# Products combined and inverted in PSUM, a head's end spread over steps, loads asked for in another order

**Profile.** How to read it: one execution, slowest core, us unless ns; L and a number is a source line. 1 busy time by engine, 2 the same in 40 slices (tenths; PEclk the granted TensorE clock), 3 DMA queues, 4 the chain that set the end, 5 groups by cost and what they waited for, 6 DMA issues and landing times.

```text
span 3879.9 us, 47345 instructions; the slowest of 8 cores (3841.6 to 3879.9 us)
## 1 busy us (share of the span) xinstructions
PE 3585.9 (92%) x16336; PEld 1598.8 (41%) x16336; DVE 2155.4 (56%) x2440; ACT 997.2 (26%) x1105; POOL 1496.4 (39%) x1389
## 2 busy tenths in 40 slices
PE   4799989999999999899999999999999998899999
PEld 2344433444434444344444444444444443344444
DVE  3438768778778778500020288778777778200001
ACT  3221133333334433200000134333434333000000
POOL 1114454555555555311111255555555554211111
PEclk8779999999999999999999999999999999999999
DMA  8333275676666666586766666666766665866665
GB/s 207 98 75 73 62 181 152 176 187 160 164 169 179 179 168 164 166 268 187 223 185 183 179 170 176 171 171 156 184 167 169 172 156 145 298 184 185 182 181 148
DMA packets 274841, 659.65 MB, mean 170 GB/s; under 512 B 33072, under 2 KB 76080, under 8 KB 270128
## 3 DMA queue, kind: packets, MB, share of 16 engines
q0 software_dynamic: 190560, 516.00, 51.7%
q1 hardware_dynamic: 84048, 140.62, 10.8%
HBM read 409.08 MB, written 58.72 MB: 121 GB/s over the span
## 4 chain that ended last, share of the span: by engine, by line
PE 69%; DVE 12%; issue 8%; DMA 5%; ACT 4%; POOL 1%; DVEq 0%; ACTq 0%; POOLq 0%; SPq 0%
PE ps_f L104 42%; PE ps_s L104 6%; PE ps_av L104 5%; PE ps_k L104 4%; PE ps_f L108 4%; ACT expT L736 3%; PE ps_s L108 2%; PE ps_av L108 2%; DVE usum L602 2%; DVE th L565 2%; DMA ring<-wd 2%; DMA wab<-wu 2%; PE ps_m L104 2%; DVE acc L700 2%; DMA x_t<-x_nat 1%
## 5 line engine op out<-in xcount | busy, mean ns | idle before, releaser
L104 PE MATMUL ps_f<-xop,wab 128*128 128x512 bf16 x6272 | 1579.8, 382 | 80.4 <-DVE usum L602 56.0
L104 PEld LDWEIGHTS ps_f<-xop,wab 128*128 128x128 bf16 x6272 | 612.4, 98 | 851.2 <-issue 139.8
L736 ACT ACTIVATE expT<-ps_s,bias,isq_sb 128x1024 bf16<-128x1024 f32 x512 | 615.5, 1202 | 752.7 <-PE ps_s L108 702.7
L828 DVE SCALAR_TENSOR_TENSOR out_sb<-ps_f,sd_sb,xT_sb 128x512 f32<-128x512 f32 x64 | 48.0, 751 | 1005.5 <-PE ps_s L108 463.1
L104 PE MATMUL ps_f<-fuse_a,ring 128*128 128x512 bf16 x1920 | 444.1, 384 | 21.0 <-DMA ring<-wd 21.0
L104 PE MATMUL ps_f<-fuse_b,ring 128*128 128x512 bf16 x1920 | 435.3, 379 | 0.0
L244 POOL DMA_DIRECT2D ring<-wd x256 | 135.6, 532 | 728.1 <-PE ps_f L108 529.8
L753 POOL TENSOR_TENSOR acc<-expT 128x1024 f32<-128x1024 bf16 x64 | 136.9, 2139 | 576.9 <-ACT expT L736 402.9
L108 PE MATMUL ps_f<-xop,wab 128*128 128x512 bf16 x896 | 341.9, 382 | 0.0
L753 POOL TENSOR_TENSOR acc<-acc,expT 128x1024 f32<-128x1024 f32 x128 | 285.8, 2233 | 67.1 <-ACT expT L736 61.9
L276 POOL TENSOR_TENSOR wab<-wab 128x1024 bf16<-128x1024 bf16 x128 | 293.0, 2289 | 13.8 <-DMA wab<-wg 7.6
(11 more groups left out here) (108 smaller groups left out, 4148.8 us busy)
## 6 DMA issues: line engine op xcount, KB each, us to landing
wab<-wg POOLq DMA_DIRECT2D x320, 512.0 KB, 4.8
wab<-wu POOLq DMA_DIRECT2D x320, 512.0 KB, 5.3
ring<-wd POOLq DMA_DIRECT2D x256, 512.0 KB, 3.6
ring<-wo POOLq DMA_DIRECT2D x64, 512.0 KB, 5.4
x_t<-x_nat SPq DMA_DIRECT2D x16, 1024.0 KB, 8.5
f_scr<-fst SPq DMA_DIRECT2D x128, 128.0 KB, 1.7
xT_sb<-xT SPq DMA_DIRECT2D x64, 256.0 KB, 3.3
fuse_b<-f_scr SPq DMA_DIRECT2D x8, 2048.0 KB, 37.4
```

Source lines behind the costliest of these rows:

```text
L104: streams["t"].append(lambda t, o=out, l=lhsT, r=rhs, a=start, z=stop: t.matmul(o, l, r, start=a, stop=z, skip_group_check=True))
L736: e = op("s", lambda s, kk=k, gg=g, rr=r, tt=t: s.activation(expT[:, kk, :], ps_s[:], AF.Exp, bias=bias[:, gg, rr, tt:tt + 1], scale=isq_s ...
```

**Old kernel.**

| what | value |
|---|---|
| time, median of 3 (range) | 3865.64 us (3858.46 to 3865.91) |
| the profiled execution's own time | 3881.47 us |
| its span, slowest core (all cores) | 3879.9 us (3841.6 to 3879.9) |
| TensorE matmuls busy | 3585.9 us, 92% |
| VectorE busy | 2155.4 us, 56% |
| ScalarE busy | 997.2 us, 26% |
| GpSimd busy | 1496.4 us, 39% |
| the chain that ended last | TensorE 69%, VectorE 12%, issue 8%, DMA 5%, ScalarE 4% |
| reciprocal on VectorE | 64 times, 3347 ns each |

**Reference program.**

```python
# x: [8, 2048, 2048]; 16 query heads, 4 key/value heads of 128; FFN 2048 -> 8192 -> 2048, int8 weights
def attn(x, W_q, W_k, W_v, W_o):
    Q = (x @ W_q).reshape(b, s, 16, 128).transpose(0, 2, 1, 3)
    K = (x @ W_k).reshape(b, s, 4, 128).transpose(0, 2, 1, 3)
    V = (x @ W_v).reshape(b, s, 4, 128).transpose(0, 2, 1, 3)
    Qr, Kr = rope(Q), rope(tile(K, 4))
    weights = softmax(einsum('bhqd,bhkd->bhqk', Qr, Kr) / 128 ** 0.5)
    return einsum('bhqk,bhkd->bhqd', weights, tile(V, 4)).transpose(0, 2, 1, 3).reshape(b, s, d) @ W_o

def ffn(x, w_gate, w_up, w_down, s_gate, s_up, s_down):
    gate = silu((x @ w_gate) * s_gate)
    up = (x @ w_up) * s_up
    return ((gate * up) @ w_down) * s_down

xn = layernorm(x)          # no weights, eps 1e-5
return x + attn(xn, ...) + ffn(xn, ...)
```

**Modification.** Units of `from_u` (pieces 0 and 3) subtract or add `usum` in the PSUM bank itself instead of into the SBUF buffers `cbuf`; the bank is free only after the result is used, and the tanh of those pieces is queued on ScalarE one product later. The reciprocal of a head's sum is written back to `ps_m`. The end of a head, before in three steps (at 1, 3 and 5 of the next head), is five calls at steps 1, 2, 3, 5 and 7, and alternate heads sum in two buffers. All of attention (262 steps) lies inside the gate/up stage, starting after 56 matmuls of a pass instead of 28. The ring's first blocks are requested in the last unit; attention's outputs and the second half of the fuse values are fetched in ten pieces over the first down projection. In the prologue V's weights and the later blocks are requested after row tiles 7 and 11, the keys of two token tiles come before the first V rows, and transposes and statistics stand in another order. The first unit's weights are requested from query head 12 on instead of 13.

```diff
@@ -23,7 +23,8 @@
 IC = 64
 NP = 2
 RING = 7
-LEAD = 28
+LEAD = 56
...
         usum = [place("usum%d" % p, [128, TS], F32, a_r[p] + 58 * KB) for p in range(NP)]
-        cbuf = [[place("cbuf%d_%d" % (p, i), [128, TS], F32, a_r[p] + 60 * KB + 2 * KB * i) for i in range(2)]
-                for p in range(NP)]
         fuse_a = [place("fuse_a%d" % p, [128, IC, TS], BF16, a_r[1 - p]) for p in range(NP)]
...
-        acc = place("acc", [128, 2 * TS], F32, a_sm)
+        acc_0 = place("acc_0", [128, 2 * TS], F32, a_sm)
+        acc_1 = [place("acc_1%d" % p, [128, 2 * TS], F32, a_r[p] + 60 * KB) for p in range(NP)]
         acc2 = place("acc2", [128, 2 * TS], F32, a_sm + 4 * KB)
         hi = place("hi", [128, TS], BF16, a_sm + 8 * KB)
         lo = place("lo", [128, TS], BF16, a_sm + 9 * KB)
-        rb = place("rb", [128, TS], F32, a_sm + 8 * KB)
         av_sb = place("av_sb", [128, TS], F32, a_sm + 10 * KB)
         ao = [place("ao%d" % i, [128, TS], BF16, a_sm + 12 * KB + KB * i) for i in range(2)]
...
             load_x(i)
-        for dst, src in ((sg_sb, sgd), (su_sb, sud), (sd_sb, sdd)):
-            scales = dma("y", l_const, lambda y, d=dst, s=src: y.dma_start(d[:], s))
...
+        proj = Blocks([wkd[g] for g in range(G)] + [wqd[h] for h in range(H)], 1, [[]] * RING)
         proj.request(3)
-        wv_loaded = dma("g", l_wv, lambda g: g.dma_start(wv_sb[:], wvd))
-        proj.request(RING - 1)
         st6_free = [None] * 2
@@ -442,46 +437,70 @@
                     vscr[:, :, tc, :], vst[vb][:].rearrange("p (g d) -> p g d", g=G)))
                 return done
+            def keys(t, g):
+                done = rotated(g, t, kscr[g][:, t * TS:t * TS + TS], kmaxs[:, g, t:t + 1])
+                if t == NT - 1:
+                    proj.release(g, done)
+
+            def ln_pair(i):
+
+                ready = ln_scale(i // 2 % 2, 0, 2, st6_free[1])
+                for k in (i, i + 1):
+                    ln_apply(k, ready)
+                    if k + 4 < 16:
+                        load_x(k + 4)
+
+            load_cs(0)
             for i in range(4):
                 stats = ln_stats(i)
+                if i:
+                    ln_transpose(i - 1, ("s", "v"))
                 ln_apply(i, ln_scale(i // 2 % 2, i % 2, 1, stats))
-                if i == 0:
-                    load_cs(0)
                 load_x(i + 4)
-                if i:
-                    ln_transpose(i - 1, ("s", "s"))
             ln_transpose(3, ("s", "v"))
+            load_cs(1)
+
+
+            for g in range(G):
+                keys(0, g)
+                ln_stats(4 + g)
+                if g % 2:
+                    ln_pair(3 + g)
+                if g >= 2:
+                    ln_transpose(2 + g, ("s", "s"))
+            wait("g", x_loaded[7])
+            wv_loaded = dma("g", l_wv, lambda g: g.dma_start(wv_sb[:], wvd))
+            for i in (6, 7):
+                ln_transpose(i, ("s", "v"))
+            for dst, src in ((sg_sb, sgd), (su_sb, sud), (sd_sb, sdd)):
+                scales = dma("y", l_const, lambda y, d=dst, s=src: y.dma_start(d[:], s))
+            for g in range(G):
+                keys(1, g)
+            load_cs(2)
+            load_cs(3)
+
+            for t, groups in ((2, [(v_rows, 0, k) for k in range(4)] + [(v_rows, 1, k) for k in range(4)]),
+                              (3, [(keys, 2, k) for k in range(4)] + [(v_rows, 2, k) for k in range(4)])):
+                for j, (what, *which) in enumerate(groups):
+                    what(*which)
+                    if j < 4:
+                        ln_stats(4 * t + j)
+                        if j % 2:
+                            ln_pair(4 * t + j - 1)
+                    if 3 <= j <= 6:
+                        ln_transpose(4 * t + j - 3, ("s", "s"))
+                    if t == 2 and j == 3:
+                        wait("g", x_loaded[11])
+                        proj.request(RING - 1)
+            for g in range(G):
+                keys(3, g)
+            for k in range(G):
+                v_last = v_rows(3, k)
             wait("v", scales)
             op("v", lambda v: v.tensor_scalar_mul(sgh[:], sg_sb[:], 0.5))
             wait("v", (done_by["v"], done_by["v"].n))
             scale_tables = op("v", lambda v: v.tensor_mul(sgu[:], sgh[:], su_sb[:]))
             wait("v", scale_tables)
-
-            def ln_part(i0, j):
-
-                if j < 4:
-                    stats = ln_stats(i0 + j)
-                    if j % 2:
-                        ready = ln_scale((i0 + j) // 2 % 2, 0, 2, stats)
-                        for k in (i0 + j - 1, i0 + j):
-                            ln_apply(k, ready)
-                            if k + 4 < 16:
-                                load_x(k + 4)
-                if 3 <= j <= 6:
-                    ln_transpose(i0 + j - 3, ("v", "s"))
-
...
-        def gate_up(p, pair_ready):
+        def gate_up(p, pair_ready, blocks):
             wait("t", *pair_ready)
-            X, U, m2, cb = xop[p], usum[p], m2c[p], cbuf[p]
...
@@ -543,8 +561,9 @@
                     mm(ps_f[bank][:], w[:, slot, d, :], X[:, x, d, :], start and d == 0, False)
                     yield
                 done = mm_last(ps_f[bank][:], w[:, slot, HB - 1, :], X[:, x, HB - 1, :], False, stop)
-                while later:
-                    later.pop(0)()
+                due, later[:] = later[:], []
+                for f in due:
+                    f()
                 return done
             def on_u(build):
@@ -552,20 +571,29 @@
                 u_last[0] = op("v", build)
                 return u_last[0]
-            def result(u, k, src, ready, freed):
+            def result(u, k, bank, ready, freed):
                 ic, up = 2 * (u // 2) + k // 2, u % 2
-                if not up:
+                src = ps_f[bank]
+
+                def squash():
                     wait("s", ready, th_free[k])
                     tanh = op("s", lambda s: s.activation(
-                        th[k][:], src, AF.Tanh, scale=sgh[:, ic:ic + 1]))
+                        th[k][:], src[:], AF.Tanh, scale=sgh[:, ic:ic + 1]))
                     def close():
                         wait("v", ready, tanh)
                         th_ready[k] = op("v", lambda v: v.scalar_tensor_tensor(
-                            th[k][:], th[k][:], 1.0, src, ALU.add, ALU.mult))
+                            th[k][:], th[k][:], 1.0, src[:], ALU.add, ALU.mult))
                         freed(th_ready[k])
                     later.append(close)
+
+                if not up:
+
+                    if k in (0, 3):
+                        later.append(squash)
+                    else:
+                        squash()
                     return
                 wait("v", ready, th_ready[k])
                 if k % 2 == 0:
@@ -576,7 +604,7 @@
                     wait("v", fst_free[b])
                     dst = fst[b][:]
                 th_free[k] = op("v", lambda v: v.scalar_tensor_tensor(
-                    dst, src, sgu[:, ic:ic + 1], th[k][:], ALU.mult, ALU.mult))
+                    dst, src[:], sgu[:, ic:ic + 1], th[k][:], ALU.mult, ALU.mult))
                 if k % 2 == 0:
                     fuse_ready[ic] = th_free[k]
                 else:
@@ -584,23 +612,20 @@
                     stored[b] = fst_free[b] = dma("y", l_fst[b], lambda y: y.dma_start(fscr[p, :, ic, :], fst[b][:]))
                 freed(th_free[k])
-            def buffered(u, k, bank, sign, done):
-
-                i = cb_turn[0] % 2
-                cb_turn[0] += 1
-                wait("v", done, u_last[0], cb_free[i])
-                c = op("v", lambda v: v.tensor_tensor(cb[i][:], ps_f[bank][:], U[:], sign))
-                f_free[bank] = [c]
+            def from_u(u, k, bank, sign, done):
+
+                wait("v", done, u_last[0])
+                c = op("v", lambda v: v.tensor_tensor(ps_f[bank][:], ps_f[bank][:], U[:], sign))
                 def freed(tok):
-                    cb_free[i] = tok
-                result(u, k, cb[i][:], c, freed)
-
-            def in_bank(u, k, bank, done):
+                    f_free[bank] = [tok]
+                result(u, k, bank, c, freed)
+
+            def to_u(u, k, bank, done):
                 def freed(tok):
                     f_free[bank] = [on_u(lambda v: v.tensor_sub(U[:], U[:], ps_f[bank][:]))]
-                result(u, k, ps_f[bank][:], done, freed)
+                result(u, k, bank, done, freed)
             for u in range(IC):
                 B, A, C, Dk = roles
...
                 copied = op("s", lambda s, b=B: s.activation(m2[:], ps_f[b][:], AF.Copy))
                 yield
                 done = yield from product(u, W11, 0, XM3, A, True, False, f_free[A])
+                if not more:
+
+                    blocks.gates[3] = [done, w_ready[1][3]]
+                    blocks.request(2)
                 wait("v", done, copied)
```

(161 more changed lines are left out.)

**Effect.** Change in run time: -5.2%.

| what | before | after |
|---|---|---|
| median (range) | 3865.77 us (3858.46 to 3887.67) | 3670.27 us (3661.31 to 3674.02) |
| ratio, 95% interval | | 0.9482 (0.9439 to 0.9524) |
| span of the profiled execution, slowest core | 3879.9 us | 3672.4 us |
| VectorE busy | 2155.4 us | 1952.4 us |
| ScalarE, GpSimd busy | 997.2, 1496.4 us | 1002.0, 1488.5 us |

A forecast was written before the change was run, and what follows sets the result against it. The prediction took TensorE, with gaps, to set the end where the change acts. Passes 65, transitions 20 and prologue 20 made 105 us off 3866, that is 3761 us, 8 times in 10 between 3700 and 3825.

The forecast's parts named there:

- the side: Whole kernel: faster with chance 0.90, within 0.2% 0.03, slower 0.07.
- The share of the stalls that would go: Gate/up passes: spreading VectorE's chain at a head's end gives back 65 of 146.5 us of waiting; the reciprocal stays one lump.
- The size of what was to be had: Gate/up passes: TensorE waits 90.5 us for the exponential and 56.0 us for the running sum, 146.5 us together.
- Less VectorE work counted as gain: Gate and up units: 128 instructions that read a bank through cbuf, some 100 us less VectorE work without SBUF-only operands.
- The rival, banks held too long: At 128 units next products wait 1 us or more for banks; 130 us lost, about 3890; chance of slower 0.07.
- Transitions: Start of the down projections: earlier block requests and attention's tail inside the pass remove nearly all of 21.0 us; 20 us.
- Prologue: Before the passes: row tile 15 to 25 us earlier with V's weights held back, work reordered for fewer waits; 20 us.

**Why the prediction was right on the side and wrong in size.**

**The main cause.** Before the change, the end of each attention head put merge, fold and split on VectorE in one lump of 3.4 us, then a reciprocal and a product in further ones. VectorE and ScalarE each work their queue in order, so the combined product of a gate unit came late, the tanh that waited for it held ScalarE for 6.2 us, and the exponential stood behind that tanh. TensorE stopped for the exponential about once in each of the 64 heads (63 times, 90.5 us) and for the running sum in most of them (46 times, 56.0 us). Spreading the five parts over steps 1, 2, 3, 5 and 7, with a second sum buffer, took this away: in the kernel before, with products already in PSUM, the spread moved the time from 1.0056 to 0.9625 of the kernel before, that is by 167 us; put back into the whole change, the lump cost 70 us (3740 against 3670). Both runs also moved the reciprocal and the product by two steps and changed the number of sum buffers; these are not parted from the pieces of the lump. The Trainium skill, page "TensorE: Matmul & The Clock Gate", section "Architectural detail: the array is 16× 32×32, not 1× 128×128", calls the queues of ScalarE and VectorE strict FIFO; the trace agrees, with the exponential starting at 1008.66 us right behind the tanh that began at 1008.03 after 6.23 us idle.

The change as a ladder of measured ratios: products in PSUM alone +0.0056; the spread -0.0431; prologue, transitions and the other start of attention together -0.0204 (from 0.9625 to 0.9421); the deferred tanh +0.0061. Sum -0.0518, about 200 us of 3866. The last three steps are differences of two ratios with intervals of 0.002 to 0.005 each way, partly from different chips, each against its own runs of the kernel before; 0.0061 is hardly more than that, and rests on the pass lengths (27.6 us shorter without the deferral) as much. The third step, about 79 us, is more than the 59.5 us by which the prologue and the down projections became shorter; whether the rest is the other start of attention or noise is open.

**The share of the stalls that would go: wrong, the step that failed.** The prediction took the waits at a head's end for VectorE's backlog, which was right, but gave back only 65 of 146.5 us, with the reciprocal that stays one piece of 3.3 us as its reason. The two passes became 148.0 us shorter, about 140 of them in the passes proper. The reciprocal was not what hurt: it still takes 3365 ns, and the wait for the exponential fell from 90.5 to 3.8 us. In the kernel before it began at 1014.24, after both stops of that head (0.75 us at 1006, 2.01 us at 1010) were over. The way that the prediction gave was not the one either: it let the exponential's buffers come free late behind VectorE's reciprocal. But in the kernel before no exponential is listed as waiting for one of VectorE's sums, while in the first pass alone ScalarE stood 60 times, 243.7 us in all, at a tanh for its combined product; and with nothing changed but the place of those tanh in ScalarE's queue, the wait for the exponential fell from 90.5 to 32.4 us.

**The size of what was to be had: wrong too.** The prediction added up two rows of TensorE's waits, for the exponential and for the running sum, to 146.5 us and took them for the whole loss of the two passes. In the down projections of the kernel before, from 1820 to 2100 us, TensorE did 1,299 matmuls without a gap, 0.2156 us each; the 4,672 of a pass need 1007 us by that. The passes took 1119.1 and 1117.9, so 223 us were lost and not 146.5. Of these, 178 were idle (length less busy time: 87.1 and 90.7 us), which is 31 more than the two rows that the prediction added up; smaller rows of the list hold most of that. The rest is in how matmuls ran beside the stops. Each stop empties the pipeline: a last matmul takes 0.38 us where the next normally follows after 0.22, an estimate of 17 us for 109 stops. And after some stops the clock was low. After the one at 1009.99, matmuls came 0.43 us apart until 1014, and the granted clock of that stretch was 0.53, near the lower of the two levels (1.2 and 2.4 GHz); after the stop of 2.23 us in the next head it stayed at 1.00:

```profile
1010.40:1014.00 3.60, 3.60 (x10) 1.30 (x9) 3.60 (x4) 1.21 (x1) 0.49 (x1) 0.53 0.97 191
1046.50:1050.10 3.60, 3.60 (x18) 1.66 (x17) 3.60 (x4) 1.33 (x2) 0.37 (x1) 1.00 0.85 167
```

Both are windows of the kernel before, and TensorE counts as busy in all of each: ten matmuls in the time of seventeen are not listed as waiting. Cut into windows of 2 us, the two passes have 12 such stretches in which matmuls ran at a clock under 0.75, against 64 heads, and busy time times what the clock lacked to 1 adds up to 22 us. So most of the 223 us were idle time, and the low clock was a small part. After the change 75 us were left (1041.5 + 1047.5 - 2 x 1007), 49 of them idle and 17 by the clock.

**Less VectorE work counted as gain: wrong in kind.** The prediction took about 100 us off VectorE through PSUM operands. The work did fall, by 203 us in all, and `th` from 1694 to 681 ns. But with products in PSUM alone VectorE had 121 us less to do and the kernel was 22 us slower, though the same edit holds banks longer, so that less work alone beside the lump was not measured. And 160 us of added work in the finished kernel cost 15 us. The removal of `cbuf` also gave the 4 KB per pass in which the second sum buffer stands; whether the spread would do as well with `cbuf` kept was not tried. The Trainium skill, page "SBUF — State Buffer", section "SBUF: two separate sides", says that VectorE instructions with two SBUF inputs and GpSimd instructions that read SBUF lock each other out for a whole instruction; the trace of the kernel before agrees. Its `th` with both inputs in SBUF has a median near that of the PSUM form (679 ns) and a long tail:

```profile
L565 DVE SCALAR_TENSOR_TENSOR th<-th,cbuf x128: 620/693/5339, 509.4 to 3295.9; 128x512 f32<-128x512 f32 x128
```

Of the 46 between 600 and 1400 us, the 17 that overlapped no tensor instruction of GpSimd took 0.62 to 0.69 us; the 29 that overlapped one took 0.81 to 5.34, 2.29 on average.

**The rival, banks held too long: real and small.** A combined product that stays in its bank could make the next products wait; the prediction put 130 us on that as the way to a slower kernel. Alone, products in PSUM did make it slower, by 22 us, with 84.5 us of waits for `th` in its whole execution. In the finished kernel that wait is 33.7 us, and most of it is the deferred tanh's: without the deferral 3.7 us are left and the kernel takes 3647.6 us. The deferral was worth 65 us where the lump stood and costs about 22 now that it is gone.

**Transitions: right in kind, about 44 us instead of 20.** The down projections became 36.6 us shorter, and about 8 us more lay between the first pass's last gate/up matmul and its down projection. TensorE no longer waits for ring blocks (21.0 us before), for the first output weights (5.3) or for a last exponential (2.1). The down projections also run nearer to the full clock: before, the first 34.3 us of one had a granted clock of 0.91.

**Prologue: right, 16 to 23 us against 20.** On the chain that ended last, row tiles in flight took 42.8% of the first 120 us before and 5.9% after, so the late row tile was cured as forecast; the transposes still wait 33.9 + 22.8 us for normalised rows and copies. The 22.9 us compare two cores of the slower kind. In the profile before, cores 2 to 5 had a granted clock of 0.88 in the first 480 us and began the first pass at 494.6 to 496.6 us, the others 0.93 and 476.9 to 479.4; after, cores 4 and 5 had 0.94 and began at 460.2 and 463.5, the others 0.90 or 0.91 and 471.1 to 476.1. So the gain is about 22 us between the slower kinds and about 16 between the faster ones; what makes a core one or the other is not shown. What of the 22.9 belongs to V's later load and what to the new order was not tried apart.

**What to carry to other kernels.**

When several engines work in-order queues, look at the longest unbroken run of secondary work in a queue and at what stands behind it on that engine and the next; cutting a 3.4 us lump into pieces gained 70 to 167 us, where taking 121 us of work away, at the price of banks held longer, gained nothing. Estimate what a stage can give from its length less its matmul count times the gapless interval, not from the longest rows of waits: here these held 146.5 of 223 us, and the rest was in smaller rows, in the emptied pipeline and in slow matmuls that count as busy. A fix for a symptom (deferring the instruction that blocks a queue) should be measured again once the cause is gone: here it turned from a gain of 65 us to a loss of 22.

**What was not expected of the hardware.**

- A reciprocal of 128x512 in place in PSUM takes 3365 ns, against 3346 from PSUM to SBUF, and an addition in place in PSUM 695 ns against 687: the destination made no difference worth naming.
- Stops of 0.75 and 2.01 us, 3.9 us apart, were followed by some 3.5 us of matmuls at about half pace (granted clock 0.53), so that this stop of 2 us cost nearer 4. Stops of 0.76 and 2.23 us, just as far apart, in the next head were not (clock 1.00), and the two passes have 12 such stretches in 64 heads.
- `th` with both inputs in SBUF was slow only where it overlapped a tensor instruction of GpSimd (600 to 1400 us of the kernel before): 0.62 to 0.69 us without, 2.29 on average and up to 5.34 with.
- Cores of one execution differed by some 12 to 17 us by the end of the query projection, with granted clocks of 0.88 and 0.93 before (0.90 and 0.94 after) in the first 480 us.
